# First loads of a graph layer with experts: block 1 of x, one half of W and block 3 of x on ScalarE's DMA queue

## The diff under test

Three loads leave SyncE's list for ScalarE's. ScalarE then issues the edge targets, block 1 of x, the router's weights, the two column loads, W's lower half and block 3 of x, and SyncE the edge sources, the last rows, block 0, W's upper half, blocks 2 and 4, and what followed before. No size, buffer or semaphore changes.

```diff
--- before.py
+++ after.py
@@ -352,12 +352,10 @@
             sp.dma_start(rows[XW:BP, :, 0:D],
                          x.rearrange("(b p) n -> p b n", p=BP)[XW:BP, :, :]).then_inc(x_tail_loaded, 16)
             load_x(0)
-            load_x(1)
-            for t in (1, 0):
-                sp.dma_start(wg[:, :, H0 + t * HALF:H0 + (t + 1) * HALF],
-                             w_gnn[:, t * HALF:(t + 1) * HALF].rearrange("(k p) n -> p k n", p=128)).then_inc(wg_loaded[t], 16)
-            for b in range(2, NB):
-                load_x(b)
+            sp.dma_start(wg[:, :, H0 + HALF:H0 + D],
+                         w_gnn[:, HALF:D].rearrange("(k p) n -> p k n", p=128)).then_inc(wg_loaded[1], 16)
+            load_x(2)
+            load_x(4)
             sp.dma_start(bias[:, H0:HXW], b_w.partition_broadcast(BP)).then_inc(bias_loaded, 16)
             sp.dma_start(br_bc[:, :], b_r.partition_broadcast(BP)).then_inc(br_loaded, 16)
             sp.dma_start(ba_bc[:, :], b_a.partition_broadcast(BP)).then_inc(ba_loaded, 16)
@@ -512,9 +510,13 @@
         @block.scalar
         def _(act):
             act.dma_start(edge_i[:, 1, :, :], dst.rearrange("(p h c) -> p h c", h=2, c=CH)).then_inc(edges_loaded, 16)
+            act.dma_start(rows[0:XW, 1, 0:D], x[BP:BP + XW, :]).then_inc(x_loaded[1], 16)
             act.dma_start(wr_rows[:, :], w_r.rearrange("(k p) e -> k (p e)", p=128)).then_inc(wr_loaded, 16)
             act.dma_start(col_rows[0:2 * KB, :], a.rearrange("(k p) -> k p", p=128)).then_inc(cols_loaded, 16)
             act.dma_start(col_rows[2 * KB:3 * KB, :], b_w.rearrange("(k p) -> k p", p=128)).then_inc(cols_loaded, 16)
+            act.dma_start(wg[:, :, H0:H0 + HALF],
+                          w_gnn[:, 0:HALF].rearrange("(k p) n -> p k n", p=128)).then_inc(wg_loaded[0], 16)
+            act.dma_start(rows[0:XW, 3, 0:D], x[3 * BP:3 * BP + XW, :]).then_inc(x_loaded[3], 16)
             act.wait_ge(ones_made, 1)
             nc.scalar.activation(warm[:, :], ones_f[0:BP, 0:1], ACT.Exp)
```

## The program it belongs to

```python
n = layernorm(x)                                  # 625 x 512
h = n @ W + b_w
s_dst, s_src = h @ a[:512], h @ a[512:]
w = exp(leaky_relu(s_dst[dst] + s_src[src] + b_a, 0.2))
alpha = w / segment_sum(w, dst)[dst]
x = x + segment_sum(alpha[:, None] * h[src], dst)
t = layernorm(x)
p = softmax(t @ Wr + br)
e, G = argmax(p), max(p)
out = x + G * (relu(t @ W1[e] + b1[e]) @ W2[e] + b2[e])
```

## Baseline

| | |
|---|---|
| median of 3 runs | 148.38 us (148.36 to 148.43) |
| the profiled execution, its own time | 148.38 us |
| its span in the profile | 146.6 us |
| TensorE busy | 136.8 us (93%) |
| VectorE busy | 110.2 us (75%) |
| ScalarE busy | 53.9 us (37%) |
| GpSimd busy | 39.4 us (27%) |
| SyncE's DMA queue | 25.80 MB |
| ScalarE's DMA queue | 0.10 MB |

### Profiler output for the unedited kernel

One profiled execution on the slowest core, in us unless ns is written; L12 is line 12 of the kernel. 1 busy time (PEld: TensorE's weight loads), 2 busy tenths in 40 slices (PEclk: granted clock), 3 DMA queues, 4 the chain that ended last, 5 costly groups with the idle time before them and its releaser, 6 DMA issues.

```text
span 146.6 us, 2687 instructions
## 1 busy us (share of the span) xinstructions
PE 136.8 (93%) x989; PEld 120.2 (82%) x989; DVE 110.2 (75%) x255; ACT 53.9 (37%) x112; POOL 39.4 (27%) x62
## 2 busy tenths in 40 slices
PE   7999999899998999999989989999999999999920
PEld 7899929678887988788879989999989898989710
DVE  0995999987787905799988364999999989867520
ACT  3253715622178600211222033373728182735000
POOL 7320708000004000225454400003260543522140
PEclk9999999999999999999999999999999999999997
DMA  4999999999930000931212225939798999110001
GB/s 114 260 312 364 236 315 390 386 387 382 378 115 7 0 0 4 420 152 34 61 51 75 62 79 187 337 87 384 276 378 269 401 304 389 52 63 27 4 34 53
DMA packets 14997, 28.70 MB, mean 196 GB/s; under 512 B 1991, under 2 KB 3219, under 8 KB 14852
## 3 DMA queue, kind: packets, MB, share of 16 engines
q1 hardware_dynamic: 13092, 25.80, 51.7%
q0 software_dynamic: 1760, 2.58, 5.7%
q10 hardware_dynamic: 128, 0.10, 0.3%
HBM read 23.78 MB, written 5.51 MB: 200 GB/s over the span
## 4 chain that ended last, share of the span: by engine, by line
PE 72%; DVE 15%; issue 4%; ACT 2%; DMA 2%; POOL 1%; DVEq 0%; POOLq 0%
PE pair L1352 20%; PE pair L1130 8%; PE pair L1178 7%; PE pair L1313 6%; PE pair L1373 5%; PE pair L1375 5%; PE pair L1374 5%; PE pair L1207 3%; PE pair L1098 2%; DVE rows L845 2%; DMA edge_i<-in_src_dram 2%; DVE stats L848 2%; PE pair L1339 2%; PE pair L1050 2%; DVE wexp_xsT L771 1%
## 5 line engine op out<-in xcount | busy, mean ns | idle before, releaser
L1352 PEld LDWEIGHTS pair<-wexp_xsT,w_sb 128*128 128x128 f32 x256 | 29.6, 192 | 1.1 <-issue 0.6
L1352 PE MATMUL pair<-wexp_xsT,w_sb 128*128 128x128 f32 x256 | 29.8, 275 | 0.5 <-DVE flags L925 0.5
L489 POOL DMA_INDIRECT out_dram<-ring_xs x8 | 15.7, 1965 | 43.2 <-DVE ring_xs L972 43.2
L751 DVE TENSOR_TENSOR ring_xs<-iota_b,key_d 125x1260 bf16<-125x1260 bf16 (+3 forms) x32 | 22.6, 759 | 1.5 <-PE pair L1178 1.2
L1207 PE MATMUL pair<-hx,wt_fill 125*125 125x265 f32 (+1 forms) x100 | 23.1, 387 | 0.0
L1207 PEld LDWEIGHTS pair<-hx,wt_fill 125*125 125x125 f32 x100 | 18.4, 188 | 2.9
L909 DVE TENSOR_TENSOR w_lo<-w_sb,w_hi 128x2048 fp32r<-128x2048 f32 x8 | 18.3, 2289 | 2.6 <-ACT w_hi L614 2.6
L1130 PE MATMUL pair<-wg,xnT 128*125 128x256 f32 (+1 forms) x80 | 19.7, 393 | 0.0
L614 ACT CAST w_hi<-w_sb 128x2048 fp32r<-128x2048 f32 x8 | 15.1, 1898 | 12.2 <-PE pair L1375 12.2
L1130 PEld LDWEIGHTS pair<-wg,xnT 128*125 128x125 f32 x80 | 14.4, 188 | 2.5 <-ACT xnT L530 0.2
L1178 PEld LDWEIGHTS pair<-ring_xs 125*126 125x126 bf16 x194 | 12.4, 138 | 1.3 <-DVE hx L784 0.6
(11 more groups left out here) (145 smaller groups left out, 194.9 us busy)
## 6 DMA issues: line engine op xcount, KB each, us to landing
w_sb<-in_L_ffn_W_dram SPq DMA_DIRECT2D x16, 1024.0 KB, 11.2
xs_dram<-wt_fill SPq DMA_DIRECT2D x1, 2068.0 KB, 13.4
ring_xs<-xs_dram SPq DMA_DIRECT2D x8, 258.5 KB, 5.0
ring_xs<-in_L_ffn_b_dram SPq DMA_DIRECT2D x1, 2048.0 KB, 6.9
rows<-in_x_dram SPq DMA_DIRECT2D x5, 224.0 KB, 7.1
wg<-in_L_gnn_W_dram SPq DMA_DIRECT2D x2, 512.0 KB, 6.1
wt_fill<-in_L_gnn_b_w_dram SPq DMA_DIRECT2D x1, 250.0 KB
rows<-in_x_dram SPq DMA_DIRECT2D x1, 130.0 KB
```

Of the source, the lines that this page charges most:

```text
L489: pool.indirect_dma_start(out=out, out_offset=bass.IndirectOffsetOnAxis(ap=xs[:, e, TOK:TOK + 1].bitcast(U32), axis=0), in_=xs[:, e, 0:D], ...
L751: ins = nc.vector.tensor_tensor(to[:, :, c0:c0 + w].rearrange("p c (w t) -> p c w t", t=2), iota_b[0:CH, i0:i0 + w].rearrange("p (w t) -> ...
L1352: last = nc.tensor.matmul(to, w1_sb[:, e % WBUF, k, f * 128:(f + 1) * 128], xsT[:, e % 2, k, :], start=(k == 0), stop=(k == KB - 1))
```

## Timing with the edit

Run time went up by 1.4%.

The changed kernel took 150.57 us (median of 4 runs, 149.81 to 151.15) beside 148.41 us before: a ratio of 1.0139, 95% interval 1.0079 to 1.0198. Its four runs lie in two pairs, 151.15 and 151.11 us with a mean granted clock of 0.975, 150.03 and 149.81 us with 0.987 and 0.988. The profiled execution is the first, 151.15 us with a span of 149.4.

A forecast was written before the change was run, and what follows sets the result against it. The prediction took the edge list's source half, landing at 3.79 us, then VectorE's keys and unbroken TensorE work, to bound the kernel. It summed 148.38 + about 0.1 = 148.5 us, range 148.2 to 149.5.

The forecast's parts named there:

- when the columns land: Column loads behind block 1 on ScalarE's queue: block 1 lands at 5.2 us, columns by about 6, in time for 6.67.
- the mis-sized term: Router and column loads following block 1 on ScalarE's queue: block 1 at 5.2 us, the columns by about 6.
- its strongest way to a slower time: Block 1 takes 7.1 us, columns land at 8.3, TensorE stops 1.7 us before its transposes: 150.1 us; slower overall 0.38.
- Bringing x and W forward: Loads of x and W: none is waited for before 30 us, so bringing them forward buys nothing by itself.
- the 0.0 to 0.4 us put down for it: Start of kernel: the source list, due at 3.79 us, may land 0.0 to 0.4 us later, TensorE following one for one.
- ScalarE's three more issues: About 0.45 us each: table load moves from 2.50 to about 4.0 us, ends near 5.3, before key copy at 6.78; no cost.
- Block 0's statistics: Statistics at 5.88 us may slip with block 0 some tenths later; hidden, as centred block ends 7.83, transposes start 8.70.

## Afterwards

### Why the prediction was wrong

The forecast was 148.5 us with a range up to 149.5, leaning to slower; the time was 150.57 us against 148.41 before.

**The cause.** ScalarE's queue carries three short loads that TensorE needs early: the router's weights (16 KB) and two column loads (4 and 2 KB). The change put 224 KB, block 1 of x, ahead of them. The columns then landed at 8.14 us, and TensorE, which takes its work in order, stood still from 6.74 to 8.18 us. With block 1 put behind the short loads instead, and everything else as changed, the kernel took 148.59 us beside 148.63 of before, a ratio of 0.9996 (0.9973 to 1.0018); with block 1 alone moved ahead of them it took 150.70 us (1.0112, 1.0053 to 1.0171). So the order on one queue made the slowdown, not the use of two.

**The step that failed: when the columns land.** The prediction had block 1 landing at 5.2 us, by the fastest load of x, and the columns "by about 6", in time for 6.67. The first half was right: block 1 landed at 1.25 + 4.0 = 5.25 us. The 0.8 us for the short loads that follow was the mis-sized term: it was 2.9 us, from 5.25 to 8.14. The short loads do not follow at the rate of a large one. With block 1 alone moved, 28 packets on ScalarE's queue and 943 on SyncE's went through between 5 and 8.2 us, the 28 before 7.6, and the columns landed at 8.27. The trickle was there before too, 24 packets beside 321 between 3 and 5.5 us, and could have been read: the last short load was issued at 2.15 us and ScalarE's queue had its last packet just after 5 us. An estimate from these rows: with the same 0.7 us from the last packet to the landing, the columns of the kernel before landed near 5.8 us, so that their margin to 6.67 was about a microsecond. Why the trickle is so slow stays open: it ran beside a full queue of SyncE's each time, but no run changed SyncE's load.

The Trainium skill, on the page "DMA: Bandwidth & Descriptors", section "Issuing engines are not separate DMA queues", says that transfers issued by different engines run on the same 16 DMA engines and interleave, and that issuing from several saves only the time of the issue. The traces agree: between 6.1 and 10 us the 16 engines were full both before and after (a share of 1.08 both times, at 323 and 299 GB/s). The Trainium skill, on the same page, section "Queues, rings and completion order", has each engine go round between the queues that have work, a packet at a time. By that alone one would expect more than 28 packets beside 943, so it does not explain the trickle; the runs here count packets and do not show their order on one engine.

**What was left out: the clock.** The prediction did name TensorE stopped by late columns as its strongest way to a slower time, 150.1 us, but left it out of the sum and of the range. It is what happened, though by another route: block 1 was to take 7.1 us there, and it took 4.0. That 150.1 lies near the runs of 149.8 to 150.0 us is therefore luck. It also held only the wait. In the profiled run the granted clock was 0.50, the lower level of 1.2 GHz, from about 8.9 to 12.1 us: TensorE had stood still for 1.44 us and then worked again for about 0.7. The idle multiplications and transposes up to the first projection took 1.42 us longer. With five more idle multiplications in place of the pause, the clock stayed at 1.00 and all four runs took 149.91 to 150.11 us. By the mean clocks it fell in two of the four runs of the change (0.975 against 0.987), and in two of the four with block 1 alone moved (0.973 and 0.977 against 0.985 and 0.986); these are the four runs above 151 us. In the 27 runs of kernels whose profile has no wait for the columns (13 of the kernel before, ten with block 1 behind the short loads, four with the pause filled) the mean was never below 0.985. So the fall goes with the pause, but a pause does not always bring it, and what decides that is not shown.

The Trainium skill, on "TensorE: Matmul & The Clock Gate", section "HAM oscillation — how this bites in real kernels", tells of waits for a transfer that send TensorE back to the lower clock. The waits of its kernel are longer than the 1.44 us here and come once in every tile of a loop; this trace shows such a fall after a single short one.

**What held.** Bringing x and W forward bought nothing, as no early work had waited for them: the best variant, with block 1 behind the short loads, equals the time before (148.59 and 148.63 us), and in its profile W's upper half even came late, at 10.95 us, and held the first projection up by 0.6 us. The source half of the edges landed 3.0 us after its issue, before and after, so the 0.0 to 0.4 us put down for it were nil. ScalarE's three more issues moved its table load to 4.05 us, as forecast, still ahead of the key copy. Block 0's statistics slipped from 5.88 to 6.54 us and its centred rows were ready at 8.20, before TensorE's planned 8.70: hidden, as forecast.

**What stays open.** Moving W's lower half and block 3 without block 1 left W's upper half late, at 11.36 us in its profile, and the first projection waited 1.0 us; its runs (149.2 to 154.3 us) were too far apart for a verdict. With the whole change the same load landed at 8.4 us. What makes it late in some kernels and runs is not shown.

### What to carry to other kernels

Before a large load goes on another queue, list what stands behind it there and when each of those is needed: a few kilobytes that gate an in-order engine come before a few hundred that nobody waits for. Size the landing of short loads from the trace, by when the last packets of their queue go and how long after that they land, not from the rate of the large transfer ahead of them. And count a new pause of TensorE twice, once as the wait and once as the chance of a lower clock behind it; work that fills the pause kept the second part away in the four runs here, but costs time itself where it outlasts the wait.

### What the runs showed of the hardware

A load of 2 KB took 5.46 us to land where one of 224 KB, issued 1.4 us ahead of it on the same queue, took 4.0. In one profile a pause of 1.44 us of TensorE, and some 0.7 us of work after it, was followed by some 3.2 us at a granted clock of 0.50; in another a pause of 1.26 us by some 3 us at 0.50. By their mean clocks, four of the eight runs of these two kernels had the fall and four had not.

The same 13 idle multiplications at the start of TensorE's program, which wait for no load, took 4.93 to 5.86 us in the six profiles. That is 0.19 to 0.23 us a row, between the 0.145 of later rows of theirs at a granted clock of 1.00 (eight in 1.16 us) and the 0.26 at 0.50 (eight in 2.08 us). An estimate from these rows: part of them ran at the lower clock, for a different time in each run, although the windows show 1.00 there.
